# Attention: value products of 32 columns in four column groups, denominators from sums of probability tiles

### What does this kernel compute?

```python
# layer 0, B=2, 56x56 tokens (NTOK=3136), 8 heads of 32 channels; keys and values on a reflect-padded map
q = heads(conv1x1(x, Wq, bq)); k = heads(conv1x1(pad(x), Wk, bk)); v = heads(conv1x1(pad(x), Wv, bv))
energy = einsum('bhdq,bhdk->bhqk', q, k)
out = einsum('bhdk,bhqk->bhdq', v, softmax(energy))
x = gamma * out + x
...                      # layer 1: attention, then a graph layer and experts, not touched
```

### Which lines change?

The values lose their column of weights: a product has 32 output rows, and the four products of a group go to the four column groups of one PSUM bank. The weights enter as the bias of the exponential (their logarithm, one value per key), so each tile of 448 columns needs its own activation. The probabilities are summed over the key tiles elementwise: tiles 0, 1 and 2 of a group (and the half tile) by Pool, tile 3 by VectorE. `fold_heads` brings the three sums across the partitions with 12 further fp32 matmuls whose moving operand is one column of ones. The probabilities have three buffers instead of two.

```diff
-                if i < KG:
-                    at = slice(2 * h, 2 * h + 2)
-                    act.activation(prob[:, (n + i) % 2, at, :], ps_s[:, at, 0:CH], ACT.Exp).then_inc(prob_ok, 1)
+                if g >= 0 and h == 0:
+                    act.wait_ge(pv, g + 1)
+                    act.wait_ge(summed, g + 1)
+                    act.wait_ge(summed_v, g // GROUPS * KG + min(g % GROUPS + 1, KG))
+                at = prob[:, (n * GROUPS + i) % SETS]
+                if i < KG:
+                    act.activation(at[:, 2 * h], ps_s[:, 2 * h, 0:CH], ACT.Exp, bias=often[:, 2 * h * KG + i:2 * h * KG + i + 1])
+                    act.activation(at[:, 2 * h + 1], ps_s[:, 2 * h + 1, 0:CH], ACT.Exp,
+                                   bias=often[:, (2 * h + 1) * KG + i:(2 * h + 1) * KG + i + 1]).then_inc(prob_ok, 1)
...
+            for n in range(NIT):                     # Pool
+                for i in range(GROUPS):
+                    if n or i:
+                        pool.wait_ge(summed, n * GROUPS + i)
+                    if i < KG:
+                        pool.wait_ge(prob_ok, n * HALVES + 2 * i + 2)
...
+                            pool.tensor_tensor(total[:, n % 2], total[:, n % 2], p[:, 0:2], ALU.add).then_inc(own_p, 1)
+                            pool.wait_ge(own_p, n * KG + i + 1)
+                            pool.tensor_tensor(total[:, n % 2, 0], total[:, n % 2, 0], p[:, 2], ALU.add).then_inc(summed, 1)
...
             def fold_heads(n):
                 pe.wait_ge(osb_ok, n + 1)
+                pe.wait_ge(summed, (n + 1) * GROUPS)
+                pe.wait_ge(summed_v, (n + 1) * KG)
...
+                sums = [total[:, n % 2, 0], total[:, n % 2, 1], total_v[:, n % 2]]
+                for q in range(TPC):
+                    for x, t in enumerate(sums):
+                        ins = pe.matmul(ps_m[0:QT, q * VW + HD:(q + 1) * VW], t[:, q * QT:(q + 1) * QT], ones[:, 0:1],
+                                        start=(x == 0), stop=(x == len(sums) - 1))
...
-                for half in range(2 if i < KG else 1):
-                    g = 2 * h + half
-                    o = 64 * half
-                    ins = pe.matmul(ps_o[o:o + VW, 0:CH], vv[0:r, slot, kt], prob[0:r, (n + i) % 2, g, :],
...
+                for g in range(4 if i < KG else 1):
+                    ins = pe.matmul(ps_o[g * HD:(g + 1) * HD, 0:CH], vv[0:r, slot, kt], at[0:r, g],
+                                    start=(i == 0), stop=(i == KG) if g == 0 else (i == KG - 1), skip_group_check=True)
...
+            def last_sums(n, i):                     # VectorE, once a group
+                p = prob[:, (n * GROUPS + i) % SETS, 3]
...
+                    dve.tensor_tensor(total_v[:, n % 2], total_v[:, n % 2], p, ALU.add).then_inc(summed_v, 1)
```

More of the change, by code:

```diff
@@ L95, in build @@
             "full": [dram(f"{x}_full", [B * C, NTOK], F32) for x in "qk"],
-            "v": dram("v_rows", [B * HEADS, P, KT * VW], F32),
+            "v": dram("v_rows", [B * HEADS, P, KT * HD], F32),
             "swap": dram("rare_by_target", [QT, P, BCAP], F32),
@@ L141, in prepare @@
         bvb = sb("bvb", [P, C], F32)
-        wk = sb("wk", [P, KT], F32)
         identf = sb("identf0", [P, P], F32)
@@ L146, in prepare @@
         vtmp = sb("vtmp", [P, 2, C], F32)
-        vrow = sb("vrow", [P, HEADS, KT, VW], F32)
+        vrow = sb("vrow", [P, HEADS, KT, HD], F32)
         raw = sb("raw", [P, 2, 2, PC], I32)
@@ L204, in _ @@
             sp.dma_start(bvb[:], a["bv"].partition_broadcast(P)).then_inc(w_in, 16)
-            sp.dma_start(wk[:], a["mult"]).then_inc(w_in, 16)
             def load_piece(i):
@@ L293, in _ @@
                             if j == 0:
-                                act.wait_ge(w_in, 16 * 7)
+                                act.wait_ge(w_in, 16 * 6)
                             if j >= 2:
@@ L307, in _ @@
                         act.wait_ge(v_out, 16 * b)
-                    act.activation(vrow[:, :, kt, 0:HD], vtmp[:, n % 2].rearrange("p (h d) -> p h d", d=HD),
-                                   ACT.Copy, scale=wk[:, kt:kt + 1]).then_inc(v_ok, 1)
+                    act.activation(vrow[:, :, kt, :], vtmp[:, n % 2].rearrange("p (h d) -> p h d", d=HD),
+                                   ACT.Copy).then_inc(v_ok, 1)
         @block.tensor
@@ L326, in _ @@
                     t += 1
-                pe.wait_ge(w_in, 16 * 7)
+                pe.wait_ge(w_in, 16 * 6)
                 for i in range(2):
@@ L353, in _ @@
             own_t.inc(dve.memset(e["col"][:, NPIECE * NSEG * CAP:HCOLS], 0.0))
-            dve.wait_ge(w_in, 16 * 7)
+            dve.wait_ge(w_in, 16 * 6)
             dve.wait_ge(const, 3)
@@ L360, in value_sums @@
                     n = vsub[0]
[L361 to L367, removed]
                     dve.wait_ge(v_ps, n + 1)
@@ L465, in attend @@
         LT = (4, 3)
+        SETS = 3
         qa = sb("qa", [P, 2, NTOK], BF16)
@@ L470, in attend @@
         kf = sb("kf", [P, 2, KG * P + KEND], F32)
-        vv = sb("vv", [P, 2, KT, VW], F32)
-        prob = sb("prob", [P, 2, 4, CH], F32)
+        vv = sb("vv", [P, 2, KT, HD], F32)
+        prob = sb("prob", [P, SETS, 4, CH], F32)
+        often = sb("often", [P, KT], F32)
+        total = sb("total", [P, 2, 2, CH], F32)
+        total_v = sb("total_v", [P, 2, CH], F32)
         osb = sb("osb", [P, CH], F32)
@@ L479, in attend @@
         lower = sb("lower", [P, 1], F32)
-        fold = sb("fold", [P, VW], F32)
+        fold = sb("fold", [P, HD], F32)
         identf = sb("identf", [P, P], F32)
@@ L532, in attend @@
         work = sem("work")
+        own_p = sem("own1_pool")
         over_ok = sem("over_ok")
@@ L536, in attend @@
         gamma_in = sem("gamma_in")
+        often_in = sem("often_in")
+        summed = sem("summed")
+        summed_v = sem("summed_v")
         COUNT, FOLD, ROWS = 0, 2, 4
@@ L576, in load @@
                 get(vv[:, slot].rearrange("p t w -> p (t w)"), s["v"][hd])
+            sp.dma_start(often[:], a["mult"]).then_inc(often_in, 16)
             load(0)
@@ L580, in _ @@
             for hd in range(2, B * HEADS):
-                sp.wait_ge(pv, (hd - 1) * NCH * HALVES)
+                sp.wait_ge(pv, (hd - 1) * NCH * GROUPS)
                 load(hd)
@@ L602, in _ @@
                                pattern=[[-1, P]], channel_multiplier=1).then_inc(const, 1)
[L604 to L608, removed]
+            for g in range(4):
+                if g == 0:
+                    pool.wait_ge(const, 1)
+                pool.wait_ge(zeroed, 2 + g)
+                ins = pool.affine_select(out=fold[:], in_=fold[:], compare_op=ALU.not_equal, fill=1.0, base=-g * HD,
+                                         pattern=[[-1, HD]], channel_multiplier=1)
+                if g < 3:
+                    ins.then_inc(zeroed, 1)
+            ins.then_inc(const, 1)
             pool.iota(lanes[:], [[1, QT]], base=0, channel_multiplier=0,
@@ L613, in _ @@
             pool.wait_ge(gamma_in, 16)
+            for n in range(NIT):
[4 more added lines that the diff above has]
+                        pool.wait_ge(prob_ok, n * HALVES + 2 * i + 2)
+                        p = prob[:, (n * GROUPS + i) % SETS]
+                        if i == 0:
+                            if n >= 2:
+                                pool.wait_ge(folded, n - 1)
+                            pool.tensor_tensor(total[:, n % 2, 0], p[:, 0], p[:, 1], ALU.add).then_inc(own_p, 1)
+                            pool.tensor_copy(total[:, n % 2, 1], p[:, 2]).then_inc(summed, 1)
+                        else:
+                            pool.tensor_tensor(total[:, n % 2], total[:, n % 2], p[:, 0:2], ALU.add).then_inc(own_p, 1)
+                            pool.wait_ge(own_p, n * KG + i + 1)
+                            pool.tensor_tensor(total[:, n % 2, 0], total[:, n % 2, 0], p[:, 2], ALU.add).then_inc(summed, 1)
+                    else:
+                        pool.wait_ge(prob_ok, (n + 1) * HALVES)
+                        pool.tensor_tensor(total[0:KEND, n % 2, 0], total[0:KEND, n % 2, 0],
+                                           prob[0:KEND, (n * GROUPS + i) % SETS, 0], ALU.add).then_inc(summed, 1)
         @block.scalar
@@ L629, in exps @@
                 act.wait_ge(score, n * HALVES + 2 * i + h + 1)
-                done = n * HALVES + 2 * (i - 2) + h + 1 if i >= 2 else (n * HALVES - 2 + h if i == 0 else n * HALVES)
-                if done > 0:
-                    act.wait_ge(pv, done)
+                g = n * GROUPS + i - SETS
+                if g >= 0 and h == 0:
[3 more added lines that the diff above has]
+                at = prob[:, (n * GROUPS + i) % SETS]
                 if i < KG:
-                    at = slice(2 * h, 2 * h + 2)
-                    act.activation(prob[:, (n + i) % 2, at, :], ps_s[:, at, 0:CH], ACT.Exp).then_inc(prob_ok, 1)
-                else:
```

(60 more changed lines are left out.)

### Where does the old version spend its time?

The page is one execution under the profiler, slowest core; times in us unless marked ns, Lnnn a source line. Parts: engine busy times, 40 slices in busy tenths (PEclk is TensorE's granted clock), DMA queues, the critical chain, the costliest instruction groups (busy, mean ns, idle before and its releaser), DMA issues. The chain is left out here.

```text
span 5469.2 us, 65836 instructions
## 1 busy us (share of the span) xinstructions
PE 4556.1 (83%) x24854; PEld 1853.7 (34%) x24854; DVE 3358.3 (61%) x7431; ACT 1764.8 (32%) x2395; POOL 547.4 (10%) x572
## 2 busy tenths in 40 slices
PE   3437999999989999999999999999666537877787
PEld 1322222333323223333333333333233315545555
DVE  7877767666677666666666666666455334444443
ACT  2322333444333334434443344434211212222222
POOL 5320000000000000000000000000010157631000
PEclk7777999999999999999999999999777558888888
DMA  5332011011010110110110110100000031100000
GB/s 152 109 105 48 1 30 30 8 30 30 1 30 1 30 30 1 31 30 1 31 30 1 31 28 3 30 1 1 9 0 0 0 53 16 14 11 9 7 6 8
DMA packets 109303, 135.04 MB, mean 25 GB/s; under 512 B 49976, under 2 KB 93448, under 8 KB 106984
## 3 DMA queue, kind: packets, MB, share of 16 engines
q1 hardware_dynamic: 98248, 127.78, 9.3%
q0 software_dynamic: 10784, 3.63, 1.1%
HBM read 90.83 MB, written 40.53 MB: 24 GB/s over the span
## 5 line engine op out<-in xcount | busy, mean ns | idle before, releaser
L914 DVE TENSOR_REDUCE part<-ps_a 128x1 f32<-128x448 f32 x2800 | 1626.0, 620 | 1081.0 <-PE ps_a L674 1074.5
L635 ACT ACTIVATE prob<-ps_s 128x896 f32<-128x896 f32 x1344 | 1171.0, 915 | 1781.1 <-PE ps_s L718 1781.1
L743 PE MATMUL ps_o<-prob,vv 128*33 128x448 f32 (+1 forms) x5600 | 1410.4, 559 | 0.0
L674 PE MATMUL ps_a<-ka,qa 128*128 128x448 bf16 x2800 | 865.6, 367 | 193.7 <-DVE part L914 159.0
L715 PE MATMUL ps_s<-qf,kf 32*128 32x448 f32 (+1 forms) x5600 | 821.5, 599 | 1.9 <-ACT prob L635 1.9
L1656 PE MATMUL ps_h<-xhT,we 128*128 x896 | 417.0, 624 | 272.6 <-ACT hid L1623 218.6
L674 PEld LDWEIGHTS ps_a<-ka,qa 128*128 128x128 bf16 x2800 | 216.6, 100 | 1089.8 <-DVE part L914 648.3
L715 PEld LDWEIGHTS ps_s<-qf,kf 32*128 32x128 f32 (+1 forms) x5600 | 235.6, 185 | 527.4 <-issue 417.2
L1693 DVE SCALAR_TENSOR_TENSOR xtok<-ps_y,gate,xtok 112x256 f32<-112x256 f32 x224 | 92.9, 477 | 508.6 <-PE ps_y L1665 508.6
L1665 PE MATMUL ps_y<-we,hid 128*112 128x256 f32 x1792 | 393.6, 379 | 0.0
L743 PEld LDWEIGHTS ps_o<-prob,vv 128*33 128x33 f32 (+1 forms) x5600 | 222.5, 110 | 461.3 <-issue 426.1
(11 more groups left out here) (229 smaller groups left out, 3265.7 us busy)
## 6 DMA issues: line engine op xcount, KB each, us to landing
qf<-q_full SPq DMA_DIRECT2D x64, 392.0 KB, 10.2
qa<-q_parts SPq DMA_DIRECT2D x64, 196.0 KB, 3.8
ka<-k_parts SPq DMA_DIRECT2D x64, 196.0 KB, 5.6
raw<-in_edge SPq DMA_DIRECT2D x8, 1024.0 KB, 5.6
v_rows<-vrow SPq DMA_DIRECT2D x2, 3300.0 KB, 10.0
vv<-v_rows SPq DMA_DIRECT2D x16, 412.5 KB, 11.8
xtok<-in_x SPq DMA_DIRECT2D x2, 3136.0 KB, 22.1
q_full<-full SPq DMA_DIRECT2D x28, 224.0 KB, 2.2
```

The costliest lines, as they stand in the source:

```text
L635: act.activation(prob[:, (n + i) % 2, at, :], ps_s[:, at, 0:CH], ACT.Exp).then_inc(prob_ok, 1)
L674: pe.matmul(ps_a[g % 2][0:w, 0:CH], qa[:, slot, q * P:q * P + w], ka[:, slot, kc * CH:(kc + 1) * CH], start=True, stop=True).then_inc(lead, 1)
L743: ins = pe.matmul(ps_o[o:o + VW, 0:CH], vv[0:r, slot, kt], prob[0:r, (n + i) % 2, g, :], start=(i == 0 and h == 0), stop=(i == KG) if half ...
L914: dve.tensor_reduce(part[0:w, m % 2, t, kc:kc + 1], ps_a[g % 2][0:w, 0:CH], AX.X, ALU.max)\
```

### How long did it take before?

| | |
|---|---|
| time, median of 3 runs | 5472.98 us (5471.64 to 5475.13) |
| the profiled execution | 5470.99 us, span 5469.2 us |
| granted TensorE clock, whole span | 0.908 |
| 1500 to 2500 us (32 steps of the attention): PE / DVE / ACT / POOL busy | 937.76 / 682.44 / 381.00 / 0.00 us |
| the same stretch: granted TensorE clock | 0.98 |

### What happened to the run time?

Slower: a run takes 8.7% more time than it did.

The changed kernel takes 5945.26 us (median of four runs, 5940.33 to 5959.79) against 5473.65 us of the kernel before in the same comparison: a ratio of 1.0866, with a 95% interval of 1.0847 to 1.0885. It is 472 us slower, where 185 us faster was forecast. The profiled execution spans 5944.2 us, and its granted TensorE clock is 0.845 (0.908 before).

What follows compares the result with a forecast made beforehand. TensorE was taken to bound the attention: 5.3 us a step saved less 2.7 of folding nets at most 2.6 (290 us). With 1 to 2 expected to survive, 185 us in all, it predicted 5290 us, range 5165 to 5470.

Steps and rivals of the forecast that it cites:

- four column groups would overlap like four row groups: TensorE's value products: a group's products fall from about 1.8 to about 0.9 us, saving about 5.3 us a step.
- Pool would need about 3.7 us a group: Pool's sums: three tiles at 1.24 us each, about 3.7 us, some 23 us a step.
- three buffers would hide Pool's work: Probability buffers: three of them should hide Pool's sums, some 23 us a step.
- VectorE's sums were priced at no more than 0.67 us each: VectorE: six operations, about 4 us a step, put it near 25; part of that holds up the maxima.
- The prediction's strongest way to the other side: Pool's and VectorE's sums slow each other and the maxima: 31.8 us a step, about 5535 us; chance of slower 0.16.
- 24 added folding instructions: TensorE's folding: 12 added products as 24 instructions of 0.12 us, mostly weight loading, cost about 2.7 us a step.
- The four exponentials of a group: Exponentials: four at 0.54 us replace two at 0.915, so a group's go from 1.8 to about 2.15 us.
- The loop of scores and exponentials: Scores (1.2 us) plus exponentials: about 3.5 us, longer than the 3.0 us of TensorE work left in an ordinary group.

### Why was the prediction wrong?

The kernel became 472 us slower because of Pool's sums. Pool's adds and those VectorE instructions that take both operands from SBUF exclude each other for the length of a whole instruction. So, by their times, do VectorE's fp32 copy within SBUF (837 ns in the changed kernel, 383 with Pool's adds cut to one column) and its scalar multiplication of four columns (790 against 229). VectorE also reduces the score maxima, which TensorE waits for in order with two buffers only, so VectorE's lost time becomes TensorE's. The waits from 1500 to 2500 us, for the products that make the score maxima, the first two lines before and the last two after the change (us in total, times, longest):

```profile
PEld ps_a L674 <- DVE part L914: 196.0, 287, 4.1
PE ps_a L674 <- DVE part L914: 59.7, 64, 3.3
...
PEld ps_a L704 <- DVE part L946: 314.2, 327, 6.0
PE ps_a L704 <- DVE part L946: 123.3, 106, 5.8
```

Per step, their weight loads (PEld) waited 6.1 us for VectorE before and 11.1 after, and TensorE itself (PE) 1.9 and 4.4. TensorE's clock falls on top, from 0.98 to 0.86 in this stretch. Two runs show it. With Pool's adds cut to one column each, and everything else of the change kept, the kernel took 5372.86 us instead of 5945.26. And the kernel before, with Pool's adds put beside it on tiles that nobody waits for, went from 5474.13 to 5882.19 us. Pool's adds do not slow the other engines directly: an exponential took 636 ns with Pool's adds whole and with both sums cut to one column, a group of four products 0.96 us in both where the clock was 1.00.

The trace shows an exclusion and not slower streaming: with VectorE's sum cut to one column, one such add took 1.57 us and ended 0.02 us after Pool's add of 896 columns. The other way round, with both sums cut, a Pool add of two columns took 3.65 us, through both of VectorE's one-hots (the two comparisons that build the edge counts). The Trainium skill, on its page "SBUF — State Buffer", sections "SBUF: two separate sides" and "Who interferes with whom", states this: a pair of SBUF ports is shared by the two engines as an exclusive lock that is held for a whole instruction, and VectorE needs it with two SBUF inputs or in its two-port modes, but not for `tensor_reduce`. The traces agree: the reductions of the maxima took 618 ns with Pool at work and 620 without, the product with one operand in PSUM 292 in both, and the first one-hot 3028 against 2369.

The runs allow a ledger, in the order in which the parts were put back. The kernel before took about 5474 us. The change with both sums cut to one column, and without their folding, took 5161.44 (312 less). With the folding of the sums it was 5339.44 (178 more), with VectorE's sums whole 5372.86 (33 more), and with Pool's sums whole 5945.26 (572 more). The parts are not independent: VectorE's sums, worth 33 us without Pool, are worth 289 us beside it (5656.26 against 5945.26), and the folding, worth 178 us without the sums, is worth 34 us with them (5911.00 against 5945.26).

Point by point:

- That four column groups would overlap like four row groups, and save 5.3 us a step, was right: the products went from 246 to 138 ns an instruction, 5.2 us for 48 of them.
- That Pool would need about 3.7 us a group came out, 2343 and 1373 ns, but partly by luck: its shortest adds took 2072 and 1127 ns, 3.2 us a group, and the rest, by the exclusion above, is Pool's own waiting for VectorE. The step that failed is the next half of that sentence, that three buffers would hide Pool's work. Buffers hide waits for data, and none was seen: ScalarE, which must wait for Pool's sums before it overwrites a buffer, is never listed as waiting for Pool from 1500 to 2500 us. What Pool holds up is VectorE's use of SBUF, for which the prediction had no term, and that cost 572 us.
- VectorE's sums were priced at no more than 0.67 us each, which put VectorE near 25 us a step. Alone they take 616 ns; beside Pool 925, and VectorE reaches 29.6 us a step.
- The prediction's strongest way to the other side named the mechanism, that Pool's and VectorE's sums slow each other and the maxima, but priced it at 62 us over the time before. It measured 472. The trace of the kernel before had a hint that was not used: in the first stage, where Pool works too, one VectorE instruction of a fixed shape ranges from 1224 to 3248 ns.
- Without most of Pool's sums (one column of each tile), the kernel took 5372.86 us against 5290 forecast, a gain of 101 instead of 185. The 24 added folding instructions a step were put at 0.12 us each and 2.7 us together (24 times 0.12 is 2.9); with both sums cut they took 0.15 us each (122.7 us for 816 of them). And the sum had no term for the clock. With both sums cut, the clock stood in one step at 0.50 for the 6 us behind the 24 small products, although TensorE's records had no gap in the 2 us before.
- The four exponentials of a group were put at 2.15 us; they took 2.2 from the first start to the last end. The loop of scores and exponentials was expected to become longer than TensorE's work. It does not explain the loss, since the kernel with it but without the sums is faster than before. How much of the gain it holds back was not isolated: with sums and folding gone, 312 us of about 590 (5.3 us for 112 steps) arrive, and the records name both VectorE's maxima and the exponentials among TensorE's waits.

The line of one VectorE instruction in the trace of the kernel before, minimum, median and maximum in ns:

```profile
L389 DVE SCALAR_TENSOR_TENSOR place<-place,dst_c x8: 1224/1582/3248, 39.4 to 337.7; 128x1024 f32<-128x1024 f32 x8
```

What the 572 us (5.1 a step) consist of can be read from 1500 to 2500 us, where Pool's adds cost somewhat more than in the mean. With them whole and cut to one column a step takes 35.4 against 29.7 us: TensorE's idle time is 5.2 against 2.0 us, and its busy time, for the same instructions, 30.2 against 27.7 us at a clock of 0.86 against 0.93. So some 3.3 us a step are waiting and some 2.4 us the lower clock (an estimate: multiplied by the clock, the busy times are alike, 25.9 and 25.8 us). Whether the waiting alone makes the clock fall was not shown by a run of its own. A wait that Pool's adds make is in the timeline of the changed kernel (start, duration in us):

```profile
2050.95 3.19 DVE L841 TENSOR_TENSOR onehot<-target_row,lanes 128x2128 bf16<-128x2128 bf16 x1
2054.06 3.13 DVE L843 TENSOR_TENSOR onehot<-target_col,lanes 128x1064 bf16<-128x1064 bf16 x1
...
2057.79 0.55 PE L704 MATMUL ps_a<-ka,qa 128*128 128x448 bf16 x1 [1.76 <-DVE part L946]
```

Beside three of Pool's adds the two one-hots take 6.2 us from first start to last end, where the kernel before needs 3.5 (2083.13 to 2086.67 us of its trace); the next maxima come late, and TensorE stands idle for 1.76 us. The clock behind a wait shows in windows of TensorE's records of the changed kernel, before, in and after a longer stretch in which it waited for VectorE's maxima:

```profile
2007.80:2011.20 3.40, 3.40 (x37) 1.85 (x36) 2.84 (x4) 2.10 (x5) 1.84 (x3) 1.00 0.02 5
2011.20:2014.30 3.10, 0.01 (x1) 0.00 (x0) 2.91 (x9) 1.95 (x4) 1.41 (x2) 1.00 0.00 0
2014.30:2018.00 3.70, 3.67 (x19) 0.93 (x23) 2.07 (x4) 0.00 (x0) 2.21 (x2) 0.54 0.00 0
```

TensorE idles for 3.1 us, and the 3.7 us that follow run at a clock of 0.54, near its lower level; the group of value products in it takes 1.72 us instead of 0.96. Of VectorE's work in that longer wait, most is list work that the change did not lengthen; one instruction before it took 1.14 us, where its group's mean was 0.42 before the change.

### What carries over to other kernels?

An idle Pool is not free capacity while VectorE works on SBUF: before work is moved there, list VectorE's instructions with two SBUF operands, or copies and scalar operations within SBUF, and charge each with a wait of up to one whole Pool instruction (here the longest sum of tile 3 took 2451 ns instead of 616, beside Pool adds of 2085 ns). In this kernel VectorE's work with an operand in PSUM, reductions of PSUM among it, kept its time beside Pool. A cheap trial is to put the planned Pool work on scratch tiles in the old kernel, where nobody waits for it: here that costs 408 us, where Pool's sums cost 572 in the changed kernel, and it would have shown the trouble before anything else was built.

### What was not expected of the hardware?

- The length of the VectorE instruction that waits does not matter: an add of one column waited as long as Pool's add still ran (511 ns on average, against 150 ns when Pool's adds are short), and a multiplication of four columns went from 229 to 790 ns.
- TensorE's clock fell from 1.00 to 0.50 behind 24 products with a moving operand of one column, with no idle time in its records in the 2 us before; without them it still fell in places, but the mean clock of the stage was 0.97 instead of 0.93, and the kernel was 178 us faster (both with the sums cut to one column).
